# Softmax denominators of the attention summed directly for every row of a head

**Profiler page.** One profiled execution on the slowest core, in us unless ns is written; L12 is line 12 of the kernel. 1 busy time (PEld: TensorE's weight loads), 2 busy tenths in 40 slices (PEclk: granted clock), 3 DMA queues, 4 the chain that ended last, 5 costly groups with the idle time before them and its releaser, 6 DMA issues. The chain is left out here.

```text
span 787.4 us, 14012 instructions
## 1 busy us (share of the span) xinstructions
PE 715.9 (91%) x4613; PEld 386.5 (49%) x4621; DVE 511.7 (65%) x879; ACT 364.2 (46%) x523; POOL 189.5 (24%) x160
## 2 busy tenths in 40 slices
PE   8999999276999999999769775899999999999997
PEld 4444444154667666666444333344444444444443
DVE  2777678478687787878555777885346552755761
ACT  5676577213535344343434554465127641666320
POOL 4000000551121211111006764244103420244000
PEclk9999999677999999999899996899999999999999
DMA  8577964440000000000001110000010001000011
GB/s 254 185 215 256 249 213 153 144 122 11 1 1 0 0 1 0 0 0 1 1 27 54 53 53 28 0 1 0 13 41 0 0 1 40 15 0 0 0 53 54
DMA packets 25758, 44.11 MB, mean 56 GB/s; under 512 B 5216, under 2 KB 7040, under 8 KB 25728
## 3 DMA queue, kind: packets, MB, share of 16 engines
q1 hardware_dynamic: 24448, 39.52, 16.0%
q0 software_dynamic: 1280, 4.20, 1.8%
HBM read 31.12 MB, written 12.58 MB: 56 GB/s over the span
## 5 line engine op out<-in xcount | busy, mean ns | idle before, releaser
L445 PE MATMUL p_row<-h,act_t 128*128 128x512 f32 x256 | 114.7, 596 | 0.0
L1173 POOL TENSOR_TENSOR wqkv_raw<-wqkv_raw 128x512 f32<-128x512 f32 x56 | 82.2, 1468 | 84.0 <-ACT wqkv_raw L1233 83.1
L1459 PE MATMUL ps_gate<-x_hi,w_gu_t 128*128 128x512 f16 x256 | 98.1, 383 | 3.0 <-ACT wqkv_raw L1228 1.6
L1459 PE MATMUL ps_gate<-x_lo,w_gu_t 128*128 128x512 f16 x256 | 98.0, 383 | 0.0
L1459 PE MATMUL ps_up<-x_hi,w_gu_t 128*128 128x512 f16 x256 | 97.0, 379 | 0.0
L1459 PE MATMUL ps_up<-x_lo,w_gu_t 128*128 128x512 f16 x256 | 97.0, 379 | 0.0
L1321 DVE TENSOR_TENSOR hid<-ps_up,wqkv_raw 128x512 f32 (+1 forms) x64 | 44.2, 691 | 77.5 <-ACT wqkv_raw L1228 38.5
L445 PEld LDWEIGHTS p_row<-h,act_t 128*128 128x128 f32 x256 | 47.1, 191 | 51.0 <-issue 51.0
L1233 ACT ACTIVATE wqkv_raw<-hid 128x512 f32 (+1 forms) x64 | 40.3, 630 | 60.0 <-DVE hid L1321 59.3
L1219 ACT CAST hn_hi<-hn_f 128x512 f32 (+1 forms) x64 | 39.2, 615 | 29.2 <-DVE hn_f L1286 25.2
L652 ACT COPY scale<-ps_den 128x512 f32<-128x512 f32 x16 | 9.4, 587 | 92.7 <-PE ps_den L993 92.7
(11 more groups left out here) (189 smaller groups left out, 1412.4 us busy)
## 6 DMA issues: line engine op xcount, KB each, us to landing
h<-in_L_ffn_w_gate_up_dram SPq DMA_DIRECT2D x16, 512.0 KB, 7.1
token_table<-h SPq DMA_DIRECT2D x32, 256.0 KB, 3.7
h<-in_L_tok_W_dram SPq DMA_DIRECT2D x7, 1024.0 KB, 8.3
qp_raw<-in_L_ffn_w_proj_dram SPq DMA_DIRECT2D x8, 512.0 KB, 3.7
out_dram<-wo_raw SPq DMA_DIRECT2D x16, 256.0 KB, 2.0
b_bc<-in_L_tok_b_dram SPq DMA_DIRECT2D x8, 256.0 KB, 6.1
h<-in_L_tok_W_dram SPq DMA_DIRECT2D x4, 256.0 KB, 4.0
wqkv_raw<-in_L_attn_Wq_dram SPq DMA_DIRECT2D x1, 1024.0 KB, 7.3
```

The lines of the kernel that those rows point to most:

```text
L445: last = nc.tensor.matmul(p_row[:, j % 2], act_t[:, c % 2, m, j * P:(j + 1) * P], w2[:, c % 2, m], start=(m == 0), stop=(m == KD - 1))
L1173: nc.gpsimd.tensor_tensor(acc, acc, sq[:, b], ALU.add).then_inc(acc_done, 1)
L1459: last = nc.tensor.matmul(bank[:, b], w_gu_t[:, k, bass.ds(col, P)], x[:, m % 2, k], start=(k == 0 and x is x2_hi), stop=(k == KD - 1 and ...
```

**Starting point.**

| | before |
|---|---|
| median of 3 runs | 787.52 us (787.04 to 789.56) |
| profiled execution, its own time | 789.2 us |
| its span in the profile | 787.4 us |
| TensorE busy (matmuls) | 715.9 us, 91% |
| VectorE busy | 511.7 us, 65% |
| ScalarE busy | 364.2 us, 46% |
| in the stretch 280 to 320 us (attention): TensorE busy | 39.34 of 40 us |
| in the same stretch: VectorE, ScalarE busy | 31.35 and 16.25 of 40 us |
| granted TensorE clock there | 1.00 |

**Reference program.**

```python
def _L0_attn_ref(x, Wq, bq, Wk, bk, Wv, bv, Wo, bo):
    q = (x @ Wq + bq).reshape(B, T, N_HEAD, HEAD_DIM)
    k = (x @ Wk + bk).reshape(B, T, N_KV_HEAD, HEAD_DIM)
    v = (x @ Wv + bv).reshape(B, T, N_KV_HEAD, HEAD_DIM)
    ...
    qk = jnp.einsum('bhtd,bhsd->bhts', xq, xk)
    qk = jnp.where(causal[None, None], qk, -jnp.inf)
    attn = jax.nn.softmax(qk, axis=-1) * N_EMBED ** (-0.5)
    o = jnp.einsum('bhts,bhsd->bhtd', attn, xv)
    o = o.transpose(0, 2, 1, 3).reshape(B, T, N_EMBED)
    return o @ Wo + bo
```

**Patch.** The denominators of a group are summed by one product over all four heads (512 columns) with a block of ones 32 columns wide, so that each of the 32 rows of a head group holds the denominator of its column. VectorE takes the reciprocal of all 512 columns from PSUM straight into `scale`. The spread products, the compact tile, ScalarE's copy and their constants go. In VectorE's step, the sine products now stand before the reciprocal, the key/value adds before the output scaling, and the query rotation after it.

```diff
-        den_ones = sb("den_ones", [P, REP, HD])
-        spread = sb("spread", [P, REP, NG, HD])
+        den_ones = sb("den_ones", [P, HD])
...
-            nc.gpsimd.memset(den_ones[:], 0.0)
-            nc.gpsimd.memset(spread[:], 0.0)
+            nc.gpsimd.memset(den_ones[:], 1.0)
             nc.gpsimd.memset(nm_s[:], 0.0).then_inc(consts, 1)
-            pool.wait_ge(consts, 1)
-            for r in range(REP):
-                nc.gpsimd.memset(den_ones[:, r, r * COPIES:(r + 1) * COPIES], 1.0)
-            nc.gpsimd.affine_select(out=spread[:], ...)
...
-            def store_scale(n):
-                act.wait_ge(spread_mm, n + 1)
-                wait(act, o_done, 2 * n)
-                nc.scalar.copy(scale[:], ps_den[:]).then_inc(scale_done, 1)
...
                 if not is_first(n):
-                    store_scale(n - 1)
                     for half in range(2):
                         round_output(n - 1, half)
...
             def invert(n):
                 dve.wait_ge(den_mm, n + 1)
-                nc.vector.reciprocal(rden[:], ps_den[:, 0]).then_inc(rden_done, 1)
+                nc.vector.reciprocal(scale[:], ps_den[:]).then_inc(scale_done, 1)
...
                 if not is_last(n):
                     store_q(n + 1)
+                    rotate_sin(n + 1)
                 if not is_first(n):
                     invert(n - 1)
...
                 if not is_last(n):
-                    rotate_sin(n + 1)
-                    rotate_query(n + 1)
+                    store_kv(n + 1, 1 - b)
                 if not is_first(n):
                     for half in range(2):
                         output(n - 1, half)
                 if not is_last(n):
-                    store_kv(n + 1, 1 - b)
+                    rotate_query(n + 1)
...
-                for r in range(REP):
-                    for g in range(NG):
-                        last = nc.tensor.matmul(ps_den[rows(g), 0], den_ones[:, r], p[:, g, r], start=(r == 0),
-                                                stop=(r == REP - 1), skip_group_check=True)
+                for g in range(NG):
+                    last = nc.tensor.matmul(ps_den[rows(g)], den_ones[:], p[:, g], start=True, stop=True,
+                                            skip_group_check=True)
                 last.then_inc(den_mm, 1)
...
-            def spread_inverse(n):
-                pe.wait_ge(rden_done, n + 1)
-                for r in range(REP):
-                    last = nc.tensor.matmul(ps_den[:, r], spread[:, r]..., rden[:], start=True, stop=True)
-                last.then_inc(spread_mm, 1)
...
                     values(n - 1, 1 - b)
-                    spread_inverse(n - 1)
```

More of the change, by code:

```diff
@@ L488, in attention_phase @@
     PARTS = 3
-    COPIES = HD // REP
     GROUPS = (0, 1, 4, 8, 12, NB)
@@ L520, in attention_phase @@
         p = sb("p", [P, NG, REP, T])
-        rden = sb("rden", [P, T])
         scale = sb("scale", [P, REP, T])
@@ L548, in attention_phase @@
         st_mm, p_done = sem("st_mm"), sem("p_done")
-        den_mm, rden_done, spread_mm, scale_done = sem("den_mm"), sem("rden_done"), sem("spread_mm"), sem("scale_done")
+        den_mm, scale_done = sem("den_mm"), sem("scale_done")
         pv_mm, o_done, ohi_done, olo_done = sem("pv_mm"), sem("o_done"), sem("ohi_done"), sem("olo_done")
@@ L592, in _ @@
             nc.gpsimd.memset(ones[:], 1.0)
-            nc.gpsimd.memset(den_ones[:], 0.0)
-            nc.gpsimd.memset(spread[:], 0.0)
+            nc.gpsimd.memset(den_ones[:], 1.0)
             nc.gpsimd.memset(nm_s[:], 0.0).then_inc(consts, 1)
-            pool.wait_ge(consts, 1)
-            for r in range(REP):
-                nc.gpsimd.memset(den_ones[:, r, r * COPIES:(r + 1) * COPIES], 1.0)
-            nc.gpsimd.affine_select(out=spread[:], in_=spread[:], compare_op=ALU.not_equal, fill=1.0, base=0,
-                                    pattern=[[-COPIES, REP], [-HD, NG], [0, HD]], channel_multiplier=1).then_inc(consts, 1)
             def rotate_cos(n):
@@ L691, in _ @@
             nc.scalar.activation(h_std[:, 0:NB - 2], h_mean[:, 0:NB - 2, 1], ACT.Sqrt).then_inc(h_std_done, 1)
-            store_scale(NB - 1)
             for half in range(2):
@@ L988, in values @@
                 last.then_inc(pv_mm, 1)
-            def spread_inverse(n):
-                pe.wait_ge(rden_done, n + 1)
-                for r in range(REP):
-                    last = nc.tensor.matmul(ps_den[:, r], spread[:, r].rearrange("p g d -> p (g d)"), rden[:], start=True, stop=True)
-                last.then_inc(spread_mm, 1)
             def output(n, r):
@@ L1031, in _ @@
             transpose_qk(0)
-            pe.wait_ge(consts, 2)
+            pe.wait_ge(consts, 1)
             pairs(pe, NB, step)
             values(NB - 1, (NB - 1) % 2)
-            spread_inverse(NB - 1)
             for r in range(REP):
```

**Predicted.** The prediction took TensorE to bound the attention blocks, busy 39.34 of 40 us. 13 steady blocks give 13.7 us, the second 1.5, last block and tail about 0.5 each: together 16 on 787.5, so 803.5 us, range 798 to 810.

**Outcome.** The edit cost 6.7% of the run time.

| | before | after |
|---|---|---|
| median | 787.62 us (787.04 to 789.56, 4 runs) | 839.72 us (839.26 to 844.02, 4 runs) |
| ratio to the kernel before | | 1.0669 (95% interval 1.063 to 1.0708) |
| span of the profiled execution | 787.4 us | 837.9 us |

The kernel is 6.7% slower: 52 us, where 16 were forecast. The range of 798 to 810 us does not hold it.

The account below looks back on a forecast made before the run.

Parts of the forecast that it names:

- the length of the reciprocal: On VectorE in each attention block, the reciprocal grows from 128 to 512 columns and takes 3.35 us.
- the saving on TensorE is waited away: TensorE loses the spread products, 1.14 us a block, but waits that away because the transposed maxima are copied later.
- the sine products, now first, take 0.88: On VectorE, the sine products before the reciprocal take 0.88 us, so the reciprocal runs from about 303.14 to 306.49.
- is the same work in the same order, so every block grows by 1.05 us: After the maxima subtraction, output projection, transposes, next scores and next maxima stay unchanged; each block grows by 1.05 us.
- The forecast term of 1.05 us: TensorE subtracts the maxima at about 308.54 instead of 307.49, after later output scaling and maxima copy: 1.05 us a block.
- the first and last blocks and the ends: Outside 13 steady blocks: second block 1.5 us, last block and tail about 0.5 us each.
- The strongest other way: Maxima reach TensorE in time; it keeps 1.14 us in some 15 blocks: about 771 us; chance of over 0.3% faster 0.06.

**Why the prediction was right in direction and wrong in size.**

**The main cause.** The change made the kernel 52 us slower (787.62 to 839.72 us, ratio 1.0669) because the reciprocal grew from 128 to 512 columns, from 0.96 to 3.35 us, in the middle of VectorE's fixed order. Everything that VectorE does behind it comes later, TensorE waits for it, and the granted clock of the waiting TensorE falls in most blocks. With the reciprocal alone cut back to 128 columns (so that three heads of four are not divided), and all the rest of the change in place, the kernel took 776.6 us, 1.8% less than the 789.5 us of the kernel before in the same series (ratio 0.9822, 0.9786 to 0.9859). The prediction had this path and its direction. It missed the size because it gave two costs on the path no price: the slowing of the sine products in their new place, and TensorE's lost clock.

**Right: the length of the reciprocal.** The prediction took 3.35 us from a reciprocal of the same shape in the feed-forward part. It took 3.35 us.

**Right: the saving on TensorE is waited away.** The prediction said that the 1.14 us which TensorE saves per block by dropping the spread products would be lost in a wait, since the copy of the transposed maxima comes later. TensorE stood idle 3.0 us in the block read, and only 0.87 us of it where the prediction looked, in front of the subtraction of the maxima; the other 2.13 us stood earlier, in front of the transposes of x, which wait for VectorE's value add behind the reciprocal. With the reciprocal of 128 columns the twelve steady blocks (the attention's blocks without its first and last ones) took 13.02 to 13.11 us instead of 13.54, which shows what the removals are worth when the wait is mostly gone.

**Wrong: "the sine products, now first, take 0.88".** This duration, in us, was taken from a place in which all but 0.26 us of GpSimd's cosine product was over before they began. In their new place, right behind the query add, they start together with GpSimd's cosine product, which waits for the same add. They took 1.85 us and the cosine product 1.52 instead of 1.27 us; nearly all the loss fell on the second sine product, 1.51 us, which ended 0.29 us after the cosine product. With the cosine product made to wait for them, they took 0.76 us and the kernel 813.24 us; with the sine products put back behind the reciprocal, 0.69 us and 815.24 us. The Trainium skill, GPSIMD Engine Reference, section Specifications, states that GpSimd shares its SBUF interfaces with VectorE, with contention for VectorE instructions that have two SBUF inputs. The trace agrees: the sine products read two SBUF tensors and slowed from 0.76 to 1.85 us, while the reciprocal, with one input from PSUM, took 3.36 us beside the same cosine product and 3.35 us without it.

**Wrong: what follows the subtraction of the maxima "is the same work in the same order, so every block grows by 1.05 us".** It was the same work, but not at the same speed: the prediction put the cost of the clock at nothing. After the waits of 2.13 and 0.87 us TensorE's granted clock fell to 0.50 (1.2 GHz), and six of the twelve output products of the block read started 0.43 us apart instead of 0.23. Between subtraction of the maxima and next maxima the block took 6.05 us instead of 4.49. When the first wait was filled with nine useless products a block, the granted clock stayed at 1.00 in the steady blocks and the kernel took 822.65 us, less than the changed kernel with less work. The waits do not decide it alone: two of the twelve steady blocks of the changed kernel had the same waits and kept their clock. The Trainium skill, TensorE: Matmul & The Clock Gate, section What's actually happening, states that the default state of the clock is throttled, that activity releases it, and that the two levels are 1.2 and 2.4 GHz. The trace agrees with both levels, 1.00 ahead of the waits and 0.50 behind them.

The price of the clock stood in the trace of the kernel before, in one of its last blocks: TensorE waits of 2.06 and 0.89 us, and behind them output products 0.43 us apart.

```profile
383.32 1.42 PE L993 MATMUL ps_den<-rden,spread 128*128 128x128 f32 x8 [2.06 <-DVE rden L800]
387.18 0.61 PE L970 MATMUL ps_s<-nm_t,ones 32*128 32x512 bf16 x4 [0.89 <-ACT nm_t L642]
388.31 0.63 PE L1000 MATMUL ps_den<-wo_hi,o_lo 128*128 128x512 f32 x1
388.74 0.63 PE L1000 MATMUL ps_den<-wo_lo,o_hi 128*128 128x512 f32 x1
```

**The sum, term by term.** The mean of the twelve steady blocks, by the starts of successive reciprocals:

| | us a block | difference |
|---|---|---|
| before the change | 13.53 | |
| changed, cosine product held back, wait filled | 14.37 | +0.84: the later output scaling, with nothing slowed |
| changed, wait filled | 15.46 | +1.09: sine products beside GpSimd |
| changed | 16.92 | +1.46: TensorE's lost clock |

The forecast term of 1.05 us measured 0.84. The prediction priced the sine products at 0.88 us, and clear of GpSimd they take 0.76. It also added two adds of 0.40 us to a reciprocal that ends at 306.49 and wrote 306.81 for the output scaling, where its own numbers give 306.89; clear of both costs the scaling starts 0.26 us behind the reciprocal's end. The two terms that were missing, together 2.55 us a block, are three quarters of the growth of these blocks.

With both of them taken away the kernel took 805.15 us, near the forecast of 803.5, and this closeness is partly luck. The twelve blocks gave 10.1 us of the 17.5 us by which the span then grew, less than the 12.6 us of twelve terms of 1.05, and the first and last blocks and the ends gave 7.4 us, where the prediction left about 3.6. The two costs also feed each other: holding back the cosine product alone shortened TensorE's first wait from 2.1 to 1.1 us, after which it kept its clock in eight of the twelve blocks (14.34 to 14.41 us) and lost it in four (15.89 to 15.96 us).

**The strongest other way** was that TensorE stays the limit and the kernel takes 771 us. It needed the maxima to come in time. With the reciprocal of 128 columns that nearly happened (776.6 us); with 512 columns it did not in any run.

**What to carry to other kernels.**

A duration read from a trace holds for the neighbours that the operation had there: when an operation is moved, look up what the other engines run at its new time, above all a GpSimd operation that waits for the same event. When a sum says that a saturated TensorE will get a wait in every round, price the clock as well: look for a stretch of the same trace where it had waited, and take the durations of the products from there; here the block at 382 to 394 us of the kernel before had it. And an operation whose time grows with its columns is worth doing in front of a spread, in the compact form, unless it stands off the path: here 0.96 us of reciprocal, 1.14 us of TensorE and a copy were cheaper than 3.35 us of reciprocal.

**What the runs showed of the hardware.**

- The reciprocal took 0.96 us for 128 columns and 3.35 us for 512, which is (3.35 - 0.96) / 384 = 6.2 ns a column; a product of two tensors, 512 columns in two instructions, took 0.69 to 0.76 us in all.
- VectorE's two sine products took 0.76 us after the query add with GpSimd still, and 1.85 us with GpSimd's cosine product started 0.04 us behind them; the cosine product took 1.52 us instead of 1.29. The first sine product took 0.43 us either way; the second took 1.51 instead of 0.42 and ended 0.29 us after the cosine product. Both engines were done 1.85 us after the first began, where 0.76 + 1.29 = 2.05. VectorE's reciprocal from PSUM beside the same cosine product lost nothing (3.36 and 1.28 us).
- Behind waits of 2.13 and 0.87 us, with 0.63 us of transposes between, TensorE's granted clock was 0.50 for about 3 us. In the twelve steady blocks with such waits it fell in ten and stayed at 1.00 in two. With waits of 1.1 and 0.87 us it fell in four of twelve. With a single wait of 0.87 us and the rest filled, or of 0.65 to 0.70 us, it stayed at 1.00 between 240 and 380 us. What exactly tips it was not tried.
